# Moving the wait for the softmax bias from the first score matmul to the first exponential

## The edit

The two score matmuls that are sent ahead of a pair's first loop waited for the copy into bias_m. They now wait for the earlier product of the maxima (m2_d), and the first exponential of the pair waits for the copy.

```diff
                 @blk.tensor
-                def _(t, p=p, nq4=nq4, bias_done=bias_done):
+                def _(t, p=p, nq4=nq4, m2_d=m2_d):
                     if nq4 == 0:
-                        t.wait_ge(vv.h, bias_done)
+                        t.wait_ge(vv.h, m2_d)
                     else:
                         t.wait_ge(sv.h, prev_exp_tail[0])
                     emit_qk(t, 0)
...
                 @blk.scalar
-                def _(s, p=p, nq4=nq4, pv15_prev=pv15_prev):
+                def _(s, p=p, nq4=nq4, pv15_prev=pv15_prev, bias_done=bias_done):
                     for kc in range(KC):
                         bA = 2 * (kc % 2)
                         s.wait_ge(tv.h, qkd[kc])
+                        if kc == 0 and nq4 == 0:
+                            s.wait_ge(vv.h, bias_done)
                         if kc >= 4:
                             s.wait_ge(tv.h, pvd[kc - 4])
```

## The program it belongs to

```python
q = (x @ Wq).reshape(b, s, HEADS, DIM_HEAD).transpose(0, 2, 1, 3)
k = (x @ Wk).reshape(b, s, HEADS, DIM_HEAD).transpose(0, 2, 1, 3)
v = (x @ Wv).reshape(b, s, HEADS, DIM_HEAD).transpose(0, 2, 1, 3)
scale = 1.0 / np.sqrt(np.sqrt(DIM_HEAD))
scores = jnp.einsum('bhqd,bhkd->bhqk', q * scale, k * scale)
weights = jax.nn.softmax(scores.astype(jnp.float32), axis=-1).astype(scores.dtype)
out = jnp.einsum('bhqk,bhkd->bhqd', weights, v)
```

## The kernel as it stood

| what | value |
|---|---|
| time, median of 2 runs | 2116.62 us (2113.07 to 2120.18) |
| the profiled execution's own time | 2114.24 us |
| its span, slowest core | 2112.7 us (cores: 2093.3 to 2112.7) |
| mean granted TensorE clock of the cores, in parts of full speed | 0.742 to 0.762 |
| busy: TensorE matmuls / VectorE / ScalarE | 990.3 / 957.5 / 749.3 us |
| exponentials, line 972, 512 of 128x1024 | 554.2 us busy, 1113 ns each |
| score matmuls, lines 921 and 923, 512 each | 209.8 and 210.0 us busy, 421 ns each |
| matmuls with v, lines 947 and 949, 512 each | 209.7 and 211.4 us busy, 410 and 413 ns each |

### Profiler output for the unedited kernel

One profiled execution on the slowest core, in us unless ns is written; L12 is line 12 of the kernel. 1 busy time (PEld: TensorE's weight loads), 2 busy tenths in 40 slices (PEclk: granted clock), 3 DMA queues, 4 the chain that ended last, 5 costly groups with the idle time before them and its releaser, 6 DMA issues.

```text
span 2112.7 us, 13463 instructions; the slowest of 8 cores (2093.3 to 2112.7 us)
## 1 busy us (share of the span) xinstructions
PE 990.3 (47%) x3912; PEld 295.9 (14%) x3912; DVE 957.5 (45%) x1073; ACT 749.3 (35%) x693; POOL 123.6 (6%) x235
## 2 busy tenths in 40 slices
PE   2412222436775757757677677675739000050022
PEld 0100000112121121211212112111104000020011
DVE  0043565553344443434434254353433885547546
ACT  0000111002836808548185382772830004403430
POOL 1000000022002020020200201100000000000000
PEclk8555666558997978989889898797969555575556
DMA  9724000022002020020200200100032010021113
GB/s 228 130 39 80 0 1 1 0 35 25 1 1 25 1 25 0 1 25 1 25 1 1 25 1 13 13 1 10 1 50 60 20 30 15 17 68 65 20 26 110
DMA packets 121025, 62.85 MB, mean 30 GB/s; under 512 B 112862, under 2 KB 112862, under 8 KB 120954
## 3 DMA queue, kind: packets, MB, share of 16 engines
q0 software_dynamic: 32336, 24.17, 8.4%
q1 hardware_dynamic: 88618, 37.82, 7.4%
HBM read 54.06 MB, written 8.45 MB: 30 GB/s over the span
## 4 chain that ended last, share of the span: by engine, by line
PE 33%; DVE 25%; ACT 19%; issue 8%; DMA 8%; DVEq 4%; ACTq 3%; POOL 0%; SPq 0%; POOLq 0%
ACT expab L972 15%; PE PS L947 5%; PE PS L921 5%; DMA wmbuf<-wmod 4%; DVEq L78 4%; PE PS L767 4%; DVE pool L81 4%; PE PS L949 3%; DVE pvstage L81 3%; PE PS L788 3%; DVE h L81 3%; ACTq L78 3%; PE PS L1287 3%; PE PS L1064 3%; ACT L81 2%
## 5 line engine op out<-in xcount | busy, mean ns | idle before, releaser
L972 ACT ACTIVATE expab<-PS,bias_m 128x1024 bf16<-128x1024 f32 x512 | 554.2, 1113 | 69.9 <-PE PS L923 61.8
L81 ACT ACT_TABLE_LOAD x50 | 64.2, 1283 | 1173.1 <-DVEq L81 684.7
L947 PE MATMUL PS<-expab,v_p 128*128 128x512 bf16 x512 | 209.7, 410 | 186.1 <-ACT expab L972 171.6
L1287 PE MATMUL PS<-q8fe,wt_ffn 128*128 128x512 bf16 x256 | 59.4, 397 | 373.8 <-DMA q8fe<-q8tok 373.8
L81 DVE RECIPROCAL pvstage<-pvstage 1x512 f32<-1x512 f32 x64 | 213.9, 3342 | 5.3
L921 PE MATMUL PS<-q_p,k_p 64*128 64x512 bf16 x512 | 209.8, 421 | 3.3 <-DVE bias_m L81 3.3
L949 PE MATMUL PS<-expab,v_p 128*128 128x512 bf16 x512 | 211.4, 413 | 0.0
L923 PE MATMUL PS<-q_p,k_p 64*128 64x512 bf16 x512 | 210.0, 421 | 0.0
L767 PE MATMUL PS<-ai,wst 128*128 128x512 bf16 x512 | 131.2, 421 | 38.1 <-DVE q_p L81 37.1
L81 DVE TENSOR_TENSOR attn_n<-pvstage,PS 64x512 bf16<-64x512 f32 x64 | 43.9, 685 | 223.6 <-PE PS L1006 216.5
L81 DVE COPY pvstage<-PS 65x512 f32<-65x512 f32 x64 | 44.1, 689 | 215.7 <-PE PS L949 213.0
(11 more groups left out here) (149 smaller groups left out, 1142.4 us busy)
## 6 DMA issues: line engine op xcount, KB each, us to landing
wmbuf<-wmod POOLq DMA_DIRECT2D x16, 768.0 KB, 9.1
x_tok<-x SPq DMA_DIRECT2D x16, 512.0 KB, 19.7
out<-x_tok SPq DMA_DIRECT2D x16, 512.0 KB, 2.6
wst<-wq POOLq DMA_DIRECT2D x64, 32.0 KB, 2.8
wst<-wk POOLq DMA_DIRECT2D x64, 32.0 KB, 2.6
wst<-wv POOLq DMA_DIRECT2D x64, 32.0 KB, 2.3
wo_sb<-wo POOLq DMA_DIRECT2D x8, 256.0 KB, 10.1
pkb<-pk POOLq DMA_DIRECT2D x2, 512.0 KB, 3.8
```

Source lines behind the costliest of these rows:

```text
L81: return f(*args, **kwargs)
L947: t.matmul(PS[:, pva, :], v_p[:, kc, 0:128], sl[:, 0:512], start=(kc == 0), stop=(kc == KC - 1))
L972: s.raw.activation(sl, PS[:, bA:bA + 2, :].rearrange("p a b -> p (a b)"), AF.Exp, bias=bias_m[:, 0:1]).then_inc(sv.h, 1)
L1287: ins = t.matmul(PS[:, i % 2, :], wt_ffn[:, fc, oc * 128:(oc + 1) * 128], q8fe[:, fc, n2 * 512:(n2 + 1) * 512], start=(fc == 0), stop=(fc ...
```

## On the chip

About level: a run takes 0.43% less time than it did.

| | before | after |
|---|---|---|
| time, median | 2116.72 us (24 runs) | 2105.95 us (25 runs) |
| ratio, with 95% interval | | 0.9957 (0.9942 to 0.9971) |
| profiled execution, its own time | 2114.24 us | 2103.38 us |
| its span, slowest core | 2112.7 us | 2101.8 us |

The changed kernel is faster by 0.43% (0.29 to 0.58%), some 9 to 11 us. In the trace of one experiment further down (the filled kernel before) the cores of one die ran at a lower clock than the others', so its cores 4 to 7 are read.

What follows compares the result with a forecast made beforehand. The prediction took the uncovered serial chain at each pair's start as the bound: 3.3 us of copy round trips removed, 0.4 us of new waits added, about -3 us from 2116.62, so 2113.5 us, range 2107 to 2120.

Steps and rivals of the forecast that it cites:

- the wait for the product of the maxima frees nothing by itself: At a pair's start, scores stay behind line 884, which needs the negated bias: start about 516.4 or 516.5, not 516.92.
- the round trip over the copy: At each pair's start, TensorE's 0.41 us idle for VectorE's bias copy goes: 3.3 us in eight pairs.
- the copy is done before the first exponential asks for it: Copy ends at 516.78, scores near 517.1; the exponential's new wait costs about 0.05 us a pair, 0.4 us in all.
- the size of that saving: Bias chain to first exponential, eight pairs: -3.3 + 0.4, about -3 us, or 0.14% of 2116.62.
- the step that took the clock out of the sum: Claimed that scores shifted by half a microsecond give no reason for two more pairs to run at TensorE's lower clock.
- a way to end slower: Two more of eight pairs at TensorE's lower clock: 44 us added, 2157 us; slower by over 2% given chance 0.01.
- time saved at the start moves the rest of the pair forward: Nothing else covers the serial bias chain, first scores and table load, so time saved there moves the rest forward.
- The term that was put at zero: Change in TensorE's clock level over the pairs; the forecast's sum held nothing for it.
- the theory that the clock decides: Rival in the experiments: the path's length moves TensorE's work in time, changing how often and long the clock falls; mostly that gains.
- the direct saving: Time saved from the bias chain to the first exponential, forecast at about 3 us over eight pairs.

Runs made afterwards that it cites:

- the filled kernel before: Kernel before plus ten matmuls, results never read, behind the early score steps of query groups 1 to 3 and the q and k projections: 2076.78 us, ratio 0.9834.
- shifted kernels: Changed kernel with two memsets in the bias chain 2104.09 us, with six 2102.32, without VectorE's negation 2110.04; kernel before without that negation 2100.64.

## Review

### Why the prediction was partly right

The main cause of the gain: with the change TensorE's clock spends less time at its lower level inside the pairs of heads. Measured from one pair's bias chain to the next one's, the eight pairs give seven spacings. In the slowest core's trace five of the seven were long before (136 to 137 us, granted clock 0.85 to 0.87) and two after (short ones take 133 us at 0.88 to 0.90), which is 10.0 us of the 10.9 us between the spans. These seven spacings hold 252 us at the lower level before and 222 us after.

Right: that the wait for the product of the maxima frees nothing by itself, because the one-column matmul ahead of it in TensorE's order still needs the negated bias; that only the round trip over the copy goes; that the copy is done before the first exponential asks for it; and the size of that saving. The forecast was 0.41 less 0.05 us a pair; the traces show 0.38. With TensorE kept busy in its waits inside the pair, in both kernels, by matmuls whose results are never read, the clock hardly falls there, and the change was worth 2.0 us by the medians (2076.78 to 2074.80, too close for these few runs to secure it) and 2.9 us in the traces of the pairs where they compare best, as forecast.

Wrong: the step that took the clock out of the sum, "the shift of half a microsecond gives no reason for that", and named the clock only as a way to end slower, at 44 us for two whole pairs at the lower level; in the traces a long spacing costs 3.45 us more than a short one. The step before it, that time saved at the start moves the rest of the pair forward, fell with it. Time saved there also changes when each wait of TensorE falls. Before, behind two equal idle times of 2.48 us at the second query group, one pair kept the clock at 1.00 and the next got 0.60 over 4 us. The second spacing is 3.9 us longer: 0.95 of it in that group, 2.06 where q, k and v are made for the next pair. In the runs, shifts of 0.13 to 0.31 us changed how many spacings were long. The term that was put at zero measured 6 to 8 us, what is left of the 9 to 11 us when the forecast 3 are taken off. That the time still came out at the lower end of the range (2107 to 2120 us) was luck: nothing in the forecast's sum stands for a change of the clock. One core of the kernel before, with the wait in it, happened to have only two long spacings, and its seven took 938.98 us; the changed kernel's slowest core took 938.80. With as many long spacings on both sides the 0.38 us a pair hardly show: the short ones on these two cores average 133.2 us before and 133.0 after. In one pair of short spacings with the same clock pattern (the fourth, core 4 before and core 3 after, 133.05 and 133.03 us) the first exponential comes 0.38 us earlier, and the first two query groups take 0.11 and 0.27 us longer: the saving is gone by their end.

That the wait itself is not what matters was shown by leaving it in. With the kernel before kept and another step of the same chain removed, the VectorE negation, the time fell from 2112.96 to 2100.64 us for a saving of 0.31 us a pair. The opposite also holds. With the changed kernel and the negation removed as well, the first scores came 0.31 us earlier still, and the kernel took 2110.04 us against 2114.83 for before: by the medians more than half of the gain went. With the bias chain of the changed kernel delayed by 0.24 us a pair through six small memsets, nothing was lost (2102.32 against 2112.96).

The Trainium skill, "TensorE: Matmul & The Clock Gate", section "HAM oscillation — how this bites in real kernels", describes a loop whose waits drop the clock again and again, so that each iteration pays for the start anew. By that rule, filling the waits should help, and the run agrees: filled, the kernel before took 2076.78 us, against 2114.83 unfilled. Its waits are for DMA; here they are for ScalarE, and behind 2.48 us of them the clock fell in some pairs and not in others. The Trainium skill, same page, "Part 1: The HAM clock gate", says that the point where the clock rises varies with where the first matmul lands; no run here shows that by itself.

What stays open: which position gives how many long spacings. Four times were written down ahead for shifted kernels by the theory that the clock decides, and all four were missed: 2113 to 2120 us against 2104.09 and 2112 to 2120 against 2102.32 (in both the memsets moved the scores less than expected), 2097 to 2106 against 2110.04, and, closest, 2102 to 2108 against 2100.64. So the runs show that most of the change goes through the clock, and not how to forecast it. Nor was it followed in more than one pair where a short spacing loses the direct saving.

### What to carry to other kernels

Where a profile shows TensorE's granted clock falling behind short waits, a saving of a few tenths of a microsecond ahead of them need not be worth its own length: it moves every later wait, and the sum can be several times as large, or of the other sign for the next such saving. Cut both traces into the repeats of the outer loop and compare lengths and granted clocks before crediting the change; if the lengths fall into two kinds, count them. A repair of the falls themselves, such as matmuls that fill the waits, was worth 38 us here, more than any of the shifts.

### What the runs showed of the hardware

Equal idle times of TensorE had different ends: behind 2.48 us the clock stayed at full speed in one pair and fell to half for about 3 us in the next, on the same core, with the same work before and after. A fall like that doesn't decide a spacing's length alone (on another core one with such a fall took 133.26 us); the whole time at the lower level parts them, 27 to 31 us in the spacings of 133 us and 34 to 42 us in those of 136 to 137. The order of long and short was also the same on many cores, though they reached the first pair at different times: five cores of the kernel before came there between 509.7 and 515.3 us of their spans, and all five show 133, 137, 136, 133, 137, 137 and 136 us in this order.
